# A fusion transformer on one Trainium2 core: the experts' down product as three float32r products, with its weights split block by block

## The chip, the cores and the metric

The kernel runs on one core of one Trainium2 chip. The time is the device time of one execution in microseconds (us), and of several executions the median. The core has five engines with queues of their own: TensorE (PE, matrix products; its weight loads are listed apart as PEld), VectorE (DVE), ScalarE (ACT), GpSimd (POOL) and SyncE (SP, which here only starts transfers). Engines run side by side and wait for each other by semaphores.

## The reference

Images of 3 x 96 x 96 become 36 patch rows and one class row each, texts of 77 tokens pass through four gated convolution layers with a decaying state, and both are joined to 32 sequences of 114 rows of 256 numbers. One attention layer with a Laplacian score follows, and then a layer of 8 experts, of which each row takes its 2 best:

```python
h = h + attn(layernorm(h), ...)
x = layernorm(h)
logits = einsum('bsd,ed->bse', x, w_router)
top_vals, top_idx = top_k(logits, 2);  rw = softmax(top_vals)
gate = einsum('bsd,efd->ebsf', x, w_gate)        # 8 experts, 512 hidden columns
up = einsum('bsd,efd->ebsf', x, w_up)
y = einsum('ebsf,edf->bsed', silu(gate) * up, w_down)
out = sum(rw * take(y, top_idx))
h = h + normalised(out) * ln_gamma + ln_beta
```

## The kernel before

**Stages.** Patch and token embedding, 32 text steps (4 layers of 8 groups), the attention over 8 groups of 4 sequences with the routing of the group before in its shadow, the split of the experts' weights, the experts, and the last normalisation. The order of the work on each engine is written out by hand; nothing reorders it.

**float32r halves.** A plain float32 product takes PE several passes. Most products here are made of three float32r products: a number is cut into an upper half (ACT copies it into a float32r tile) and a lower half (the number minus its upper half), and upper x upper, upper x lower and lower x upper are added up in PSUM. The experts' gate weights and half of their up weights are kept so for all 8 experts (wg_hi, wg_lo, wu_hi, wu_lo). The down weights (wd_s, 4 chunks of 128 hidden rows, each with 8 experts x 256 columns) stay plain float32.

**The experts.** The routing has placed each row at its two experts' places in a table in memory (xrows). The table is worked off in 64 blocks of 128 rows that have one expert each; its number stands in expert_i. For block j:

- SP loads the rows into one of two buffers x_g (load_block, line 719) when block j-2 has been turned and its targets have been read.
- PE turns them (turn_block, line 1560); ACT copies them to x_hi and x_raw (turn, lines 1010 and 1012), DVE makes x_lo (lower_x, line 2087).
- PE makes gate (lines 1570 and 1573) and up (lines 1578 and 1579, the last a plain float32 product); ACT applies Silu to the gate into f_sg (gate, line 1017); DVE multiplies by up into f_h (hidden, line 2066).
- DVE reads from the rows' extra columns where each result row goes and with what weight (destinations, lines 2072 to 2076).
- PE turns f_h (turn_hidden, line 1585), DVE copies it to f_ht (hidden_turned, line 2082), and PE makes the down product (down, line 1593): one plain float32 product for each of 4 chunks, of the turned hidden rows and 256 weight columns of this expert, which PE finds by an expert number that it loads into a register just ahead of it.
- ACT scales the result (back_half, line 1024), and POOL adds it to the rows of the result in memory, row by row (send, line 1217); it waits for the send before to land.

PE's order in a step (expert_step) is gate and up of block j, the turn of block j+1, the down product of block j-1, the turn of j's hidden rows. ACT's is gate(j), turn(j+1), back_half(j-1). DVE's is hidden(j), lower_x(j+1), destinations(j), hidden_turned(j), and on every second block the addition of the last normalisation's bias to one sequence (add_bias, line 2092).

**Attention roots.** Two normalisations lie in an attention step g: that of the group g+2 ahead of the attention (norm_ahead) and that of the group g-1 ahead of the router (routed_scale). DVE gathers mean and variance, POOL adds epsilon (line 1168) and takes the power -1/2 (line 1170) on 114 x 4 numbers for each, and DVE makes the bias from them (norm_bias, routed_bias). POOL's order in a step is five sends of routed rows of group g-3 (line 1188), the root for g+2, the root for g-1, and three sends.

Of the kernel before, what the change touches and what calls it, by code (L numbers as in the profile page):

```python
# [13 lines left out]
P = 128  # L14
BATCH, TXT, PATCHES = 32, 77, 36
SEQ = 1 + PATCHES + TXT
D = 256
# [166 lines left out]
def build(nc, patches, patches_tail, tokens, tok_w, tok_b, cls, pos_enc, tok_emb, pos_emb, w_in, w_b, w_c, w_out,  # L184
          small, ln_gb, wqk, wv, bv, rel_bias, w_gate, w_up, w_down, ffn_gb, consts, out):
    ctx = ExitStack()
    with ctx:
# [10 lines left out]

        cst = sb("cst", [P, CONSTS])
# [5 lines left out]
        expert_no = cst[0:SEQ, C_EXP:C_EXP + EXPERTS]  # L205
        bias_t = sb("bias_t", [SEQ, SEQ])
# [6 lines left out]
        minus_half = sb("minus_half", [P, GB])  # L213
# [10 lines left out]
        a_mv = sb("a_mv", [SEQ, GB, 2])  # L224
        a_rs = sb("a_rs", [SEQ, 2, GB])
# [12 lines left out]
        arena_b = sb("arena_b", [P, 8928])  # L238
# [93 lines left out]
        WD_COLS = EXPERTS * D  # L332
# [11 lines left out]
        m_mv = part(arena_a, GB * 2, rows=SEQ).rearrange("p (k s) -> p k s", k=GB)  # L344
        m_rs = part(arena_a, GB * 2, rows=SEQ).rearrange("p (s k) -> p s k", s=2)
# [19 lines left out]
        LAST_LAG = 3  # L365
        SENT_FIRST = 5
# [35 lines left out]
        SETS_AT = GB * D + DC * GS + 2 * GS + GB * D + 2 * GS  # L402
# [17 lines left out]
        at[0] = SETS_AT + WD_COLS  # L420
        f_sg = part(arena_b, FFN)
        f_h = part(arena_b, FFN)
        f_ht = [part(arena_b, FFN).rearrange("p (c t) -> p c t", c=FC) for _ in range(2)]
# [52 lines left out]
        a_bn, a_var, m_bn, m_var, m_seq = sem("a_bn"), sem("a_var"), sem("m_bn"), sem("m_var"), sem("m_seq")  # L476
        a_stats, a_rstd, a_norm = sem("a_stats"), sem("a_rstd"), sem("a_norm")
# [5 lines left out]
        m_stats, m_rstd, m_norm, m_tr, m_trc = sem("m_stats"), sem("m_rstd"), sem("m_norm"), sem("m_tr"), sem("m_trc")  # L483
# [10 lines left out]
        f_hm, f_htc, f_dm, f_yc, f_dest, f_sign = sem("f_hm"), sem("f_htc"), sem("f_dm"), sem("f_yc"), sem("f_dest"), sem("f_sign")  # L494
# [244 lines left out]
        def _(act):  # L739
# [274 lines left out]
            def gate(j):  # L1014
                act.wait_ge(f_gm, j + 1)
                wait(act, f_hh, j)
                act.activation(f_sg, bank[0][:, :], ACT.Silu).then_inc(f_silu, 1)  # L1017

            def back_half(j, m):
                k = m % 2  # L1020
                act.wait_ge(f_dm, j + 1)
# [12 lines left out]
            turn(1, 1)  # L1034
            for j in range(1, DEST_SETS):
                expert_step(j, j)
# [23 lines left out]
        def _(pool):  # L1060
# [105 lines left out]
            def rsqrt(mv_, rs, stats_sem, count, chain, rstd_sem):  # L1166
                pool.wait_ge(stats_sem, count)
                v = chain.inc(pool.tensor_scalar(rs[:, 1, :], mv_[:, :, 1], EPS, None, ALU.add))
                chain.wait(v)
                pool.tensor_tensor(rs[:, 0, :], rs[:, 1, :], minus_half[0:SEQ, 0:GB], ALU.pow).then_inc(rstd_sem, 1)  # L1170

            def norm_ahead(g):
                wait(pool, a_norm, g)
                rsqrt(a_mv, a_rs, a_stats, g + 1, Chain(pool, a_var, 1, g), a_rstd)

            def routed_scale(g):
                wait(pool, m_norm, g)
                rsqrt(m_mv, m_rs, m_stats, g + 1, Chain(pool, m_var, 1, g), m_rstd)
# [62 lines left out]
        def _(pe):  # L1241
# [339 lines left out]
            def turn_hidden(j, k):  # L1581
                pe.wait_ge(f_hh, j + 1)
                wait(pe, f_htc, j)
# [35 lines left out]
        def _(dve):  # L1619
# [277 lines left out]
            def norm_bias(g):  # L1897
                dve.wait_ge(a_rstd, g + 1)
# [35 lines left out]
            def routed_bias(g):  # L1934
                dve.wait_ge(m_rstd, g + 1)
# [158 lines left out]
            def expert_step(j, m, pair, last=False):  # L2094
# [121 lines left out]
```

## Time and profile before

| | |
|---|---|
| median of 3 runs | 1105.52 us (1104.97 to 1109.91) |
| profiled execution, its own time | 1109.44 us |
| its span, first to last instruction | 1106.7 us |
| mean granted clock of PE | 0.938 of full speed |
| busy: PE, PEld | 958.9 us (87%), 827.1 us (75%) |
| busy: DVE, ACT, POOL | 747.5 us (68%), 600.1 us (54%), 600.4 us (54%) |
| chain that ended last, by engine | PE 68%, POOL 8%, DVE 7%, DMA 5%, issue 5%, ACT 4%, SP's queue 2% |
| costliest line in the chain of the experts | L1593, 10% of the span |

A row of the page or of the trace names the source line, the engine, the operation, and what it writes and reads by the program's tiles. Parts of the two big work areas all bear the names arena_a and arena_b. The chain of waits is followed back from the last instruction: at each step to what released it, or to the instruction before it on its engine. "x8" behind a piece says how many instructions were joined. PE's records overlap each other, so that the distance of two starts, and not a record's length, is what a pass costs.

### The profile page before, as it was taken

To read this page: it belongs to the slowest core of one execution; us is meant where nothing else is said; L and a number is where in the kernel's file an instruction comes from. 1 tells how busy PE (TensorE), PEld (TensorE's weight loads), DVE (VectorE), ACT (ScalarE), POOL (GpSimd) and SP (SyncE) were. 2 spreads that over 40 slices of the span, in tenths; PEclk is the share of its full clock that TensorE was granted. 3 is DMA by queue.
4 is the path that set the end of the run, shared out by engine and by line. 5 is a ranking of instruction groups with operands and counts; after the bars stand their busy time and mean duration, and the time that the engine had idled before them with its cause. 6 is when DMAs were issued, how large, how long until landed. Compare 5 with 4: busy or idle time off the path is not lost.

```text
span 1106.7 us, 20271 instructions
## 1 busy us (share of the span) xinstructions
PE 958.9 (87%) x5678; PEld 827.1 (75%) x5679; DVE 747.5 (68%) x1955; ACT 600.1 (54%) x1340; POOL 600.4 (54%) x642
## 2 busy tenths in 40 slices
PE   5887999999999999998998951699999999999910
PEld 4677998999999999997666641577777777777710
DVE  1566999999999999998687757244444444444447
ACT  0466877878788878665787752122222322222224
POOL 4534887678767876897537768122222222222236
PEclk8998999999999999999999965799999999999965
DMA  9451001000100000011277245123323333333264
GB/s 276 139 153 58 1 1 67 2 1 1 68 1 1 2 25 1 25 59 56 58 235 230 60 139 175 36 45 48 49 48 48 50 48 48 48 48 48 43 150 135
DMA packets 54749, 75.46 MB, mean 68 GB/s; under 512 B 9366, under 2 KB 46996, under 8 KB 52630
## 3 DMA queue, kind: packets, MB, share of 16 engines
q1 hardware_dynamic: 32926, 49.47, 14.8%
q0 software_dynamic: 16640, 18.53, 10.2%
q10 hardware_dynamic: 5112, 6.59, 2.2%
q8 instruction: 34, 0.56, 0.2%
q14 instruction: 37, 0.30, 0.1%
HBM read 45.38 MB, written 29.14 MB: 67 GB/s over the span
## 4 chain that ended last, share of the span: by engine, by line
PE 68%; POOL 8%; DVE 7%; DMA 5%; issue 5%; ACT 4%; SPq 2%; POOLq 0%; ACTq 0%; DVEq 0%
PE bank L1278 16%; PE bank L1593 10%; PE bank L1342 8%; PE bank L1570 6%; PE bank L1579 5%; PE bank L1578 4%; POOL xrows L1188 3%; PE bank L1573 3%; PE bank L1585 2%; DMA xtok<-in_tok_emb,tokens_s 2%; PE bank L1326 2%; SPq L551 1%; POOL xtok L1067 1%; PE bank L1327 1%; PE bank L1337 1%
## 5 line engine op out<-in xcount | busy, mean ns | idle before, releaser
L1217 POOL DMA_INDIRECT yrows<-arena_a,dest_i x64 | 99.2, 1550 | 268.8 <-ACT arena_a L1024 258.0
L1747 DVE SCALAR_TENSOR_TENSOR arena_b<-bank,sml,arena_b 128x304 f32<-128x304 f32 (+2 forms) x384 | 194.2, 522 | 14.9 <-ACT arena_b L793 11.9
L1278 PE MATMUL bank<-xt_hi,w_hi 128*128 128x308 f32 x512 | 163.4, 319 | 5.7 <-DVE arena_b L1747 4.2
L1278 PE MATMUL bank<-x_low,w_hi 128*128 128x308 f32 x512 | 157.8, 308 | 0.0
L1278 PE MATMUL bank<-xt_hi,w_lo 128*128 128x308 f32 x512 | 157.3, 307 | 0.0
L2066 DVE TENSOR_TENSOR arena_b<-bank,arena_b 128x512 f32<-128x512 f32 x64 | 44.3, 692 | 140.8 <-PE bank L1579 76.9
L1105 POOL TENSOR_TENSOR u_halves<-arena_b,u_halves 128x308 fp32r<-128x308 f32 x128 | 107.1, 851 | 36.6 <-ACT arena_b L805 36.5
L1099 POOL TENSOR_TENSOR y_lo<-arena_b,y_hi 128x308 fp32r<-128x308 f32 x128 | 109.0, 862 | 32.7 <-ACT y_hi L817 32.5
L1278 PEld LDWEIGHTS bank<-xt_hi,w_hi 128*128 128x128 f32 x512 | 98.1, 192 | 9.6 <-DVE arena_b L1747 7.5
L1593 PE MATMUL bank<-arena_b 128*128 x384 | 98.4, 392 | 2.0 <-issue 1.0
L1278 PEld LDWEIGHTS bank<-xt_hi,w_lo 128*128 128x128 f32 x512 | 98.5, 192 | 0.0
L1278 PEld LDWEIGHTS bank<-x_low,w_hi 128*128 128x128 f32 x512 | 97.9, 191 | 0.0
L1188 POOL DMA_INDIRECT xrows<-arena_b,slot_i x64 | 77.8, 1215 | 33.8 <-issue 23.0
L1017 ACT ACTIVATE arena_b<-bank 128x512 f32<-128x512 f32 x64 | 38.3, 598 | 86.1 <-PE bank L1573 86.1
L793 ACT ACTIVATE arena_b<-bank,sml 128x308 f32<-128x308 f32 x128 | 76.8, 600 | 11.3 <-PE bank L1278 5.1
L2082 DVE COPY arena_b<-bank 128x512 f32<-128x512 f32 x64 | 44.2, 691 | 56.7 <-PE bank L1585 56.7
L1342 PE MATMUL bank<-w_hi,y_hi 128*128 128x256 f32 (+1 forms) x320 | 82.3, 284 | 0.0
L1342 PE MATMUL bank<-w_lo,y_hi 128*128 128x256 f32 (+1 forms) x320 | 81.7, 282 | 0.0
L1024 ACT ACTIVATE arena_a<-bank,row_wt 128x256 f32<-128x256 f32 x64 | 30.3, 474 | 93.8 <-PE bank L1593 93.8
L1593 PEld LDWEIGHTS bank<-arena_b 128*128 128x128 f32 x384 | 67.8, 189 | 16.2 <-issue 6.9
L1755 DVE SCALAR_TENSOR_TENSOR bank<-arena_b,sml,bank 128x308 f32<-128x308 f32 x128 | 68.2, 534 | 13.7 <-PE bank L1327 13.0
L1010 ACT ACTIVATE x_hi<-bank 128x256 fp32r<-128x256 f32 x64 | 24.5, 383 | 96.1 <-PE bank L1560 96.1
(210 smaller groups left out, 2559.8 us busy)
## 6 DMA issues: line engine op xcount, KB each, us to landing
arena_b<-xrows SPq DMA_DIRECT2D x64, 129.5 KB, 2.1
wg_raw<-in_w_gate SPq DMA_DIRECT2D x4, 1024.0 KB, 7.9
yrows<-arena_b SPq DMA_DIRECT2D x1, 3648.0 KB, 18.3
h_all<-seq SPq DMA_DIRECT2D x8, 448.0 KB
w_raw<-in_w_in SPq DMA_DIRECT2D x3, 1024.0 KB, 4.9
arena_b<-in_w_down SPq DMA_DIRECT2D x3, 1024.0 KB, 8.8
wu_raw<-in_w_up SPq DMA_DIRECT2D x2, 1024.0 KB, 8.3
wu_s<-in_w_up SPq DMA_DIRECT2D x2, 1024.0 KB, 7.5
```

What stands on the lines that cost most here:

```text
L793: act.activation(u[s % 2][:, c, :], x_bank(c)[:, 0:GT], ACT.Identity, bias=SML(W_CB + s // GROUPS * FC + c), scale=conv_w(s // GROUPS, c, ...
L1099: pool.tensor_tensor(y_half(y_lo, s, c), y_full[:, c, :], y_half(y_hi, s, c).bitcast(F32), ALU.subtract)\
L1105: pool.tensor_tensor(u_halves[s % 2][:, 1, c, :], u[s % 2][:, c, :], u_halves[s % 2][:, 0, c, :].bitcast(F32), ALU.subtract).then_inc(pool ...
L1188: pool.indirect_dma_start(xrows, bass.IndirectOffsetOnAxis(ap=to, axis=0), a_x[g % ROW_SETS][:, b, :], None).then_inc(x_sent[g % ROW_SETS] ...
L1217: pool.indirect_dma_start(yrows, bass.IndirectOffsetOnAxis(ap=dest_i[:, m:m + 1], axis=0), f_y[m % 2], None, compute_op=ALU.add).then_inc( ...
L1278: mm = pe.matmul(out_, in_half(w, layer, d, slice(c * P, (c + 1) * P)), x[:, d, :], start=(k == 0), stop=(k == len(pairs) - 1))
L1342: return pe.matmul(out_tile(j), y[:, c, PAIR_AT[j]:PAIR_AT[j] + PAIR_ROWS[j]], out_half(w, s // GROUPS, c), start=False, stop=stop, skip_g ...
L1570: pe.matmul(bank[0][:, :], x_hi[:, k, d, :], w[:, d, cols], start=(d == 0 and w is wg_hi), stop=False)
L1579: pe.matmul(bank[1][:, :], x_raw[k], wu_s[:, cols], start=False, stop=True).then_inc(f_um, 1)
L1593: mm = pe.matmul(bank[4 + k][:, 0:D], f_ht[k][:, c, :], wd_s[c][:, bass.ds(e * D, D)], start=(c == 0), stop=(c == FC - 1))
L1747: dve.scalar_tensor_tensor(acc[:, :, back_:TXT], x[:, :, 0:TXT - back_], conv_w(s // GROUPS, c, tap), acc[:, :, back_:TXT], ALU.mult, ALU. ...
L1755: dve.scalar_tensor_tensor(y1, u[s % 2][:, c, :], SML(W_D + s // GROUPS * FC + c), y1, ALU.mult, ALU.add)\
```

## The change

In the experts, the down product is made of float32r halves. Neither the turned hidden rows nor the down weights are kept in halves for all experts: for each block ACT copies its expert's 256 columns of each chunk to an upper half (upper_down) and DVE subtracts for the lower half (lower_down), into one buffer for each chunk, as soon as the product of the block before has read this chunk. Four new waits of PE (wd_lower, one for each chunk) and four of ACT (f_dm, now counted by chunks) go with it. The turned hidden rows are cut likewise: ACT copies them from PSUM (upper_hidden), DVE subtracts (lower_hidden, in the place of hidden_turned). ACT and DVE load the expert's number into registers, PE's down product does so no longer. Silu writes to f_h, and DVE's product is made in place there. DVE reads the targets of block j+1 instead of block j in step j. The new buffers lie over memory that the attention has used.

In the attention, the means, variances and roots of both normalisations lie side by side, and in the steps that have both POOL takes them in one addition and one power on 114 x 8 numbers (both_scales), counted by one semaphore.

```diff
@@ scalar
             def gate(j):
                 act.wait_ge(f_gm, j + 1)
-                wait(act, f_hh, j)
-                act.activation(f_sg, bank[0][:, :], ACT.Silu).then_inc(f_silu, 1)
+                wait(act, f_hm, j)
+                act.activation(f_h, bank[0][:, :], ACT.Silu).then_inc(f_silu, 1)
+
+            def upper_down(j):
+                e = act.value_load(expert_i[0:1, bass.ds(j, 1)], min_val=0, max_val=EXPERTS - 1)
+                for c in range(FC):
+                    wait(act, f_dm, (j - 1) * FC + c + 1)
+                    act.activation(wd_half[c][:, 0, :], wd_s[c][:, bass.ds(e * D, D)], ACT.Copy).then_inc(wd_upper, 1)
+
+            def upper_hidden(j):
+                act.wait_ge(f_hm, j + 1)
+                wait(act, f_dm, j * FC)
+                act.activation(ht_hi[:, :, :], bank[3][:, :].rearrange("p (c t) -> p c t", c=FC), ACT.Copy)\
+                    .then_inc(ht_upper, 1)
...
             def expert_step(j, m):
                 gate(j)
                 turn(j + 1, 1 - m % 2)
+                upper_down(j)
                 back_half(j - 1, (m - 1) % DEST_SETS)
+                upper_hidden(j)
 
             act.wait_ge(tbl_ready, 2)
+            act.wait_ge(ld_ffn, 16 * (len(FFN_PIECES) + FC))
             turn(0, 0)
+            upper_down(0)
             gate(0)
             turn(1, 1)
+            upper_hidden(0)
...
             gate(BLOCKS - 1)
+            upper_down(BLOCKS - 1)
             back_half(BLOCKS - 2, DEST_SETS - 2)
+            upper_hidden(BLOCKS - 1)
             back_half(BLOCKS - 1, DEST_SETS - 1)
@@ gpsimd
+            def rsqrt(which, turn_):
+                mv_, rs = both_mv[:, which, :], both_rs[:, :, which]
+                pool.tensor_scalar(rs[:, 1, :], mv_[:, :, 1], EPS, None, ALU.add).then_inc(b_var, 1)
+                pool.wait_ge(b_var, turn_ + 1)
+                return pool.tensor_tensor(rs[:, 0, :], rs[:, 1, :], minus_half[0:SEQ, which], ALU.pow)
...
+            def both_scales(ahead, routed):
+                wait(pool, a_norm, ahead)
+                pool.wait_ge(a_stats, ahead + 1)
+                wait(pool, m_norm, routed)
+                pool.wait_ge(m_stats, routed + 1)
+                rsqrt(slice(0, 2 * GB), ahead).then_inc(rstd_done, 1)
...
                 if has(g - 3):
                     send_rows(g - 3, 0, SENT_FIRST)
-                if has(g + 2):
+                if g == 0:
                     norm_ahead(g + 2)
-                if g == 0:
                     pool.memset(padbuf[:, :], 0.0).then_inc(pad_zero, 1)
-                if has(g - 1):
+                elif has(g + 2):
+                    both_scales(g + 2, g - 1)
+                elif has(g - 1):
                     routed_scale(g - 1)
@@ tensor
             def turn_hidden(j, k):
                 pe.wait_ge(f_hh, j + 1)
-                wait(pe, f_htc, j)
+                wait(pe, ht_lower, j)
...
             def down(j, k):
-                e = pe.value_load(expert_i[0:1, bass.ds(j, 1)], min_val=0, max_val=EXPERTS - 1)
-                pe.wait_ge(f_htc, j + 1)
+                pe.wait_ge(ht_lower, j + 1)
                 wait(pe, f_yc, j - 1)
                 for c in range(FC):
-                    mm = pe.matmul(bank[4 + k][:, 0:D], f_ht[k][:, c, :], wd_s[c][:, bass.ds(e * D, D)], start=(c == 0),
-                                   stop=(c == FC - 1))
-                mm.then_inc(f_dm, 1)
+                    pe.wait_ge(wd_lower, j * FC + c + 1)
+                    pe.matmul(bank[4 + k][:, 0:D], ht_hi[:, c, :], wd_half[c][:, 0, :], start=(c == 0), stop=False)
+                    pe.matmul(bank[4 + k][:, 0:D], ht_hi[:, c, :], wd_half[c][:, 1, :], start=False, stop=False)
+                    pe.matmul(bank[4 + k][:, 0:D], ht_lo[:, c, :], wd_half[c][:, 0, :], start=False, stop=(c == FC - 1))\
+                        .then_inc(f_dm, 1)
@@ vector
             def norm_bias(g):
-                dve.wait_ge(a_rstd, g + 1)
+                dve.wait_ge(rstd_done, g + 1)
...
             def routed_bias(g):
-                dve.wait_ge(m_rstd, g + 1)
+                dve.wait_ge(rstd_done, ROUTED_AFTER + g + 1)
...
             def hidden(j, k):
                 dve.wait_ge(f_silu, j + 1)
                 dve.wait_ge(f_um, j + 1)
-                wait(dve, f_hm, j)
-                dve.tensor_tensor(f_h, bank[1][:, :], f_sg, ALU.mult).then_inc(f_hh, 1)
+                dve.tensor_tensor(f_h, bank[1][:, :], f_h, ALU.mult).then_inc(f_hh, 1)
+
+            def lower_down(j):
+                e = dve.value_load(expert_i[0:1, bass.ds(j, 1)], min_val=0, max_val=EXPERTS - 1)
+                for c in range(FC):
+                    dve.wait_ge(wd_upper, j * FC + c + 1)
+                    dve.tensor_tensor(wd_half[c][:, 1, :], wd_s[c][:, bass.ds(e * D, D)], wd_half[c][:, 0, :].bitcast(F32),
+                                      ALU.subtract).then_inc(wd_lower, 1)
...
-            def hidden_turned(j, k):
-                dve.wait_ge(f_hm, j + 1)
-                wait(dve, f_dm, j - 1)
-                dve.tensor_copy(f_ht[k], bank[3][:, :].rearrange("p (c t) -> p c t", c=FC)).then_inc(f_htc, 1)
+            def lower_hidden(j):
+                dve.wait_ge(ht_upper, j + 1)
+                dve.tensor_tensor(ht_lo[:, :, :], bank[3][:, :].rearrange("p (c t) -> p c t", c=FC),
+                                  ht_hi[:, :, :].bitcast(F32), ALU.subtract).then_inc(ht_lower, 1)
...
                 hidden(j, k)
                 if not last:
                     lower_x(j + 1, 1 - k)
-                destinations(j, k, m)
-                hidden_turned(j, k)
+                    destinations(j + 1, 1 - k, (m + 1) % DEST_SETS)
+                lower_down(j)
                 if k == 1:
                     add_bias(pair)
+                lower_hidden(j)
...
             lower_x(0, 0)
+            destinations(0, 0, 0)
```

## Rows read from the trace of the kernel before

**Rows 1.** Stretch of the experts: us, PE, PEld, DVE, ACT, POOL busy, PEclk, DMA, GB/s.
```profile
730.00:1040.00 310.00, 309.83 (x1409) 235.91 (x1409) 133.06 (x365) 91.54 (x225) 87.88 (x57) 1.00 0.31 48
```

**Rows 2.** Chain of waits from 760 to 1040 us, shares by line.
```profile
by line: PE bank L1593 34.0%; PE bank L1570 17.7%; PE bank L1579 15.6%; PE bank L1578 12.5%; PE bank L1573 8.4%; PE bank L1585 8.0%; PE bank L1560 4.0%; issue 0.1%
```

**Rows 3.** Chain of waits, two down products: start us, us, what.
```profile
1040.97 1.86 PE bank L1593 x8
...
1046.43 1.78 PE bank L1593 x8
```

**Rows 4.** Chain of waits at the end of the text layers, the out product.
```profile
527.71 3.68 PE bank L1342 x30
```

**Rows 5.** The out product's line: duration ns min/median/max, first and last start us, forms.
```profile
L1342 PEld LDWEIGHTS bank<-w_hi,y_hi x320: 167/188/334, 82.9 to 529.8; 128*128 128x128 f32 x128, 128*104 128x104 f32 x32
```

**Rows 6.** Groups by line, 730 to 1040 us: busy us, mean ns | idle before, releaser.
```profile
L2066 DVE TENSOR_TENSOR arena_b<-bank,arena_b 128x512 f32<-128x512 f32 x56 | 38.7, 692 | 120.7 <-PE bank L1579 65.4 <-ACT arena_b L1017 31.4 <-issue 23.8
L1017 ACT ACTIVATE arena_b<-bank 128x512 f32<-128x512 f32 x57 | 34.1, 598 | 73.7 <-PE bank L1573 73.7
L1024 ACT ACTIVATE arena_a<-bank,row_wt 128x256 f32<-128x256 f32 x56 | 26.5, 474 | 79.5 <-PE bank L1593 79.5
L2092 DVE TENSOR_TENSOR h_all<-h_all,arena_a 114x256 f32 x28 | 11.6, 416 | 0.0
```

**Rows 7.** The text layers' upper half on ACT, its line, columns as in rows 5.
```profile
L817 ACT ACTIVATE y_hi<-arena_b x128: 446/462/467, 77.9 to 528.8; 128x308 fp32r<-128x308 f32 x128
```

**Rows 8.** Timeline of one step: start us, us, engine, line, operation, tiles.
```profile
864.77 1.56 PE L1593 MATMUL bank<-arena_b 128*128 x6
...
865.25 0.27 ACT L1012 ACTIVATE arena_a<-bank 128x128 f32<-128x128 f32 x1
...
866.19 0.21 DVE L2076 TENSOR_SCALAR row_wt<-arena_b,row_sign 128x1 f32<-128x1 f32 x1
```

**Rows 9.** Chain of waits at the start of the experts, 690 to 735 us.
```profile
709.98 1.99 PE bank L1593 x8
...
717.09 0.04 SPq L718
...
717.74 0.04 SPq L719
...
717.88 2.81 DMA arena_b<-xrows
...
721.83 1.99 PE bank L1593 x8
```

**Rows 10.** Chain of waits at the end of the experts: the last two scatters.
```profile
1054.63 3.82 DMA yrows<-arena_a,dest_i
...
1059.21 3.78 DMA yrows<-arena_a,dest_i
```

**Rows 11.** Chain of waits after the attention, sends of routed rows.
```profile
664.75 2.27 POOL xrows L1188
...
667.32 1.90 POOL xrows L1188
...
671.72 1.12 POOL xrows L1188
```

**Rows 12.** Groups by line, 655 to 690 us, columns as in rows 6.
```profile
L1880 DVE TENSOR_TENSOR wg_lo<-wg_raw,wg_hi 128x2048 fp32r<-128x2048 f32 x4 | 9.0, 2287 | 0.0
```

**Rows 13.** Chain of waits in the attention, POOL's two roots.
```profile
578.54 0.30 POOL a_rs L1168
...
580.30 1.05 POOL arena_a L1170
```

**Rows 14.** Groups by line on POOL, 500 to 690 us, columns as in rows 6.
```profile
L1094 POOL TENSOR_TENSOR arena_b<-arena_b,minus_half 128x3 f32<-128x3 f32 x3 | 2.6, 879 | 0.3
```

More of the change, by code:

```diff
@@ L196, in build @@
         yrows = nc.dram_tensor("yrows", (YROWS, D), F32, kind="Internal").ap()
+        with ExitStack() as const_memory:
+            const_memory.enter_context(nc.sbuf_tensor("cst_kept", [P, C_TRI], F32))
+            wd_half_c = const_memory.enter_context(nc.sbuf_tensor("wd_half_c", [P, 2, D], F32R))
+        assert C_TRI + 2 * D == C_BUCKET + P
         cst = sb("cst", [P, CONSTS])
@@ L205, in build @@
         expert_no = cst[0:SEQ, C_EXP:C_EXP + EXPERTS]
+        with ExitStack() as score_memory:
+            wd_half_a = [score_memory.enter_context(nc.sbuf_tensor(f"wd_half_a{k}", [P, 2, D], F32R)) for k in range(2)]
+        assert 4 * D <= 4 * SEQ + 2 * D + SEQ
         bias_t = sb("bias_t", [SEQ, SEQ])
@@ L212, in build @@
         warm = sb("warm", [1, 2])
-        minus_half = sb("minus_half", [P, GB])
+        minus_half = sb("minus_half", [P, 2 * GB])
         tab_s = sb("tab_s", [SEQ, 32])
@@ L223, in build @@
         a_st = sb("a_st", [SEQ, GB, 6])
-        a_mv = sb("a_mv", [SEQ, GB, 2])
-        a_rs = sb("a_rs", [SEQ, 2, GB])
+        both_mv = sb("both_mv", [SEQ, 2 * GB, 2])[:, :, :]
+        both_rs = sb("both_rs", [SEQ, 2, 2 * GB])[:, :, :]
+        a_mv, m_mv = both_mv[:, 0:GB, :], both_mv[:, GB:2 * GB, :]
+        a_rs, m_rs = both_rs[:, :, 0:GB], both_rs[:, :, GB:2 * GB]
         row_wt = sb("row_wt", [P, DEST_SETS])
@@ L235, in build @@
         at = [0]
-        arena_b = sb("arena_b", [P, 8928])
+        SETS_AT = GB * D + DC * GS + 2 * GS + GB * D + 2 * GS
+        WD_COLS = EXPERTS * D
+        ARENA_B = 8928
+        with ExitStack() as hidden_memory:
+            hidden_memory.enter_context(nc.sbuf_tensor("sets_kept", [P, SETS_AT + WD_COLS], F32))
+            wd_half_b = hidden_memory.enter_context(nc.sbuf_tensor("wd_half_b", [P, 2, D], F32R))
+            ht_hi = hidden_memory.enter_context(nc.sbuf_tensor("ht_hi", [P, FC, P], F32R))
+            ht_lo = hidden_memory.enter_context(nc.sbuf_tensor("ht_lo", [P, FC, P], F32R))
+        HIDDEN_COLS = 2 * D + 2 * FC * P
+        wd_half = (*wd_half_a, wd_half_b, wd_half_c)
+        arena_b = sb("arena_b", [P, ARENA_B])
         at[0] = 0
@@ L343, in build @@
         m_st = part(arena_a, GB * 6, rows=SEQ).rearrange("p (k s) -> p k s", k=GB)
-        m_mv = part(arena_a, GB * 2, rows=SEQ).rearrange("p (k s) -> p k s", k=GB)
-        m_rs = part(arena_a, GB * 2, rows=SEQ).rearrange("p (s k) -> p s k", s=2)
         lg = part(arena_a, GB * 8, rows=SEQ).rearrange("p (k e) -> p k e", k=GB)
@@ L365, in build @@
         LAST_LAG = 3
+        ROUTED_AFTER = 3
         SENT_FIRST = 5
@@ L419, in build @@
         assert at[0] <= SETS_AT
-        at[0] = SETS_AT + WD_COLS
-        f_sg = part(arena_b, FFN)
+        at[0] = SETS_AT + WD_COLS + HIDDEN_COLS
         f_h = part(arena_b, FFN)
-        f_ht = [part(arena_b, FFN).rearrange("p (c t) -> p c t", c=FC) for _ in range(2)]
         at[0] = in_experts
@@ L493, in build @@
         f_tr, f_trc, f_gm, f_um, f_silu, f_hh = sem("f_tr"), sem("f_trc"), sem("f_gm"), sem("f_um"), sem("f_silu"), sem("f_hh")
-        f_hm, f_htc, f_dm, f_yc, f_dest, f_sign = sem("f_hm"), sem("f_htc"), sem("f_dm"), sem("f_yc"), sem("f_dest"), sem("f_sign")
+        f_hm, f_dm, f_yc, f_dest, f_sign = sem("f_hm"), sem("f_dm"), sem("f_yc"), sem("f_dest"), sem("f_sign")
+        ht_upper, ht_lower, wd_upper, wd_lower = sem("ht_upper"), sem("ht_lower"), sem("wd_upper"), sem("wd_lower")
         y_sent = [sem(f"y_sent{k}") for k in range(2)]
@@ L1164, in text_step @@
                     lower_input(i + 2, 1)
[L1166 to L1170, printed above, removed]
+            def rsqrt(which, turn_):
[3 more added lines that the diff above has]
+                return pool.tensor_tensor(rs[:, 0, :], rs[:, 1, :], minus_half[0:SEQ, which], ALU.pow)
             def norm_ahead(g):
                 wait(pool, a_norm, g)
-                rsqrt(a_mv, a_rs, a_stats, g + 1, Chain(pool, a_var, 1, g), a_rstd)
+                pool.wait_ge(a_stats, g + 1)
+                rsqrt(slice(0, GB), g).then_inc(rstd_done, 1)
             def routed_scale(g):
                 wait(pool, m_norm, g)
-                rsqrt(m_mv, m_rs, m_stats, g + 1, Chain(pool, m_var, 1, g), m_rstd)
+                pool.wait_ge(m_stats, g + 1)
+                rsqrt(slice(GB, 2 * GB), ROUTED_AFTER + g).then_inc(rstd_done, 1)
+            def both_scales(ahead, routed):
[4 more added lines that the diff above has]
+                rsqrt(slice(0, 2 * GB), ahead).then_inc(rstd_done, 1)
             def send_rows(g, first, last):
```

10 lines of the change are left out of this document (4 added, 6 removed).

## The prediction

> **What bounds the kernel now.** I read the table of stretches first. From 730 to 1040 us, where the 64 blocks of the experts run, PE is busy 309.83 of 310 us at full clock, while DVE is busy 43%, ACT 30% and POOL 28% of it [rows 1]. Then the chain of waits for this stretch: all of it is PE's, 34.0% of 280 us on the down product's line alone [rows 2]. The reader should see that nothing but PE sets the time there, so that a change is worth what it takes off PE's step, as long as no other engine takes over.
>
> One step runs from one down product to the next: 1040.97 to 1046.43, 5.46 us [rows 3]; the mean is (1046.43 - 721.83) / 59 = 5.50, from block 2's down product to block 61's [rows 3, 9]. The down product's share is 0.34 x 5.50 = 1.87 us. It is 8 PE passes (4 chunks of plain float32, two records each); where they run without a gap they take 1.78 us [rows 3], so about 0.09 us a step is a gap. By the code PE's queue loads the expert's number there, between the two turns of the next block and the first pass.
>
> **The down product.** It becomes 12 float32r passes of 256 columns. The kernel has such passes already, in the text layers' out product (one chunk's weights loaded for each pass, waits among them): 30 took 3.68 us, 0.123 each [rows 4]. So 12 x 0.123 = 1.47 us instead of 1.87: 0.40 us less a step. Bounds: if the gap of 0.09 us stays (other waits take the place of the expert's number), 1.78 - 1.47 = 0.31; if a gap of the same order before the first pass closes too, 0.46. The far bound is a weight load that isn't hidden: 188 ns [rows 5] x 12 = 2.26 us, 0.39 us slower; but the 0.123 us between passes in rows 4, each with such a load, excludes that. I take 0.40.
>
> The value load, its address arithmetic and the moving operand's register leave PE; ACT and DVE take them.
>
> **What must fit beside PE.** The new step is 5.50 - 0.40 = 5.10 us. Count from T, the first pass of down(j-1). ACT gets four chunk copies, SBUF to SBUF, 256 columns. The nearest row is such a copy of 308 columns at 0.462 [rows 7]; 512 columns out of PSUM took 0.598 [rows 6], which is (0.598 - 0.462) / 204 = 0.0007 a column, so 256 columns some 0.43. I take that, with 0.60 (the 512 columns) as the far upper end. DVE gets four subtractions of 256 columns with both inputs in SBUF: 0.416 by the residual's addition [rows 6]. The hidden rows' split costs ACT a 512-column copy (0.598) and DVE a 512-column operation (0.692) in place of the copy of the same size.
>
> ACT: its second copy of the block's input ends at T + 0.75 (865.25 + 0.27 against 864.77) [rows 8]. The expert's number then takes 0.65 us, as on SP's queue, 717.09 to 717.74 [rows 9]; ACT has no such row, and part of it may hide under the copies, so 0 to 0.65. Four copies: T + 3.12. The chunk waits (pass 3, 6, 9 and 12 of down(j-1), the last at T + 1.47) are over before each copy's turn comes. The scaled result of j-1 (0.474) ends at T + 3.59, the hidden rows' upper half at T + 4.19. What is queued behind these waits on ACT is the next block's Silu, whose gate passes follow on down(j-1), four turns and six passes of 512 columns; it is wanted for a product that DVE makes only after the up passes, at the end of the step. So ACT adds 4 x 0.43 + 0.60 + 0.65 = 3.0 us to the 30% of 5.50 that it has [rows 1]: 4.6 of 5.10.
>
> DVE: the targets end at T + 1.63 [rows 8], at the same place in the step as before, but for the block after. Expert's number 0.65: T + 2.28. Four subtractions: T + 3.96. On every second block the residual's addition, 0.42: T + 4.38. Then the lower half, 0.69, which for the upper half's sake begins no sooner than T + 4.25: T + 4.94, or T + 5.07 on every second block. Down(j) wants it at T + 5.10. This count puts nothing on top of anything else, so there is between 0 and some 0.5 us of room: the tightest point of the change, and the reason for two of the rivals.
>
> **Targets a block ahead.** They free an input buffer a block earlier, so the row load is no longer issued inside the step that precedes its use. At the start that load is on the chain: 2.81 us of DMA between 717.88 and 720.69, and two steps from 709.98 to 721.83 take 11.85 us where 2 x 5.50 = 11.0 are due [rows 9]. I count 0.9 us gained once. Later in the loop PE has no idle time to give back for it [rows 1].
>
> **Sum for the experts.** Of 63 step intervals the last 59 run alike: 59 x 0.40 = 23.6 us. Of the four at the start three have a down product: 3 x 0.40 = 1.2, and 0.9 for the load. Block 0's copies run under the six passes of its gate product. At the end ACT makes block 63's copies ahead of block 62's result: 0.2 us later, while the last result waits for the scatter before it in either version. Together 25.5 us.
>
> **Attention roots in one power.** POOL has two pairs in a step, an addition and a power, from 578.54 to 581.35: 2.81 us, and DVE's reciprocal waits for the end of them [rows 13]. A power of 4 columns takes 1.05 us, one of 3 columns 0.879 [rows 13, 14]: 0.17 a column, so 8 columns about 1.72, between 1.05 (no growth) and 2.10 (in proportion). One pair is then some 2.1 us: 0.7 less in each of the two steps where the chain runs through POOL, 1.4 us. In the first two merged steps POOL waits for DVE's statistics instead, and the routed root comes 0.67 later, of which I let half through: 0.7 us lost. Net 0.7 gained, between 2.8 gained and 1.3 lost. The root a_rs for the group ahead is wanted only a step later, so that its added wait for the routed statistics costs nothing.
>
> **Total:** 25.5 + 0.7 = 26.2 us. The profiled execution took 1109.44 us (span 1106.7), 3.9 above the median of 1105.52; against the profiled one the sum gives 1083.2, against the median **1079.3 us**, which I forecast. With the down term at 0.31 to 0.46 (18 to 27 us over the 59) and the bounds of the roots it is 1073 to 1087.
>
> **Rivals.**
>
> A, the scatter takes over. POOL sends each block's rows only when those before have landed. Where both are ready, two sends stand 1059.21 - 1054.63 = 4.58 us apart [rows 10]: 0.5 us under the new step. A send of another kind took 2.27 us in place of 1.12 and the next 1.90 [rows 11], while DVE ran subtractions of 2.29 us with two SBUF inputs [rows 12]. With 0.78 to 1.15 added the distance would be 5.36 to 5.73: 59 x 0.14 = 8 us gained to 59 x 0.23 = 14 lost, 1096 to 1118 with the 1.6 us of start and roots. Against it: the subtractions here are 0.42 us long, so a send that waits for the end of one loses 0.42 at most (5.00, still under 5.10), and they end at T + 3.96 while the send can't start before the scaled result at T + 3.59, when at most the last of them runs. Chance 0.08.
>
> The Trainium skill ("SBUF — State Buffer", SBUF: two separate sides) says that a VectorE operation with two SBUF inputs and a GpSimd operation that reads SBUF take a shared port pair for a whole instruction, the other fully blocked. Rows 11 agree in that sends grew; as each lost less than one subtraction of 2.29 us, though these stood in a row, it waited for one of them and not for the run. If the run of four blocked it, the distance would be 4.58 + 4 x 0.42 = 6.26 and the kernel slower by some 45 us.
>
> B, slower: ACT's queue holds the upper half back. It stands behind four copies and the scaled result. At 0.60 a copy it ends at T + 0.75 + 0.65 + 2.4 + 0.47 + 0.60 = 4.87, the lower half with a hand-over at T + 5.66: the step is 5.66 and the time 1105.5 + 59 x 0.16 - 0.9 - 0.7 = about 1113. It decides from some 0.55 us a copy on. For it speaks that ACT has no row of a copy whose input stands in a register; against it that 308 columns took 0.462 [rows 7]. Chance 0.05.
>
> C, the same hand-over, but only part of it: DVE's 0.65 for the number and its two extra waits make the step 5.3 us. 59 x 0.20 = 12 us, with the 1.6 us of start and roots 1092. Chance 0.09.
>
> D, PE's own gain fails because weight loads stay visible among chunk waits: the step stays at 5.50, 1104 with the rest. Rows 4 speak against. Chance 0.02.
>
> **How the numbers follow.** Forecast 0.76, A 0.08, B 0.05, C 0.09, D 0.02. Faster by over 0.5% (about what can be told from no change here, 1100 us) are the forecast, C and a good third of A: 0.88. Within 0.5%: D and a part of A, 0.05. Slower: B and the last part of A, 0.07. The range takes in C: 1070 to 1096.
>
> **What would show it.** The down line at 12 passes of about 0.12 us in each step, gate products 5.1 us apart, PE still busy without a break, the chain all PE. The upper half of the hidden rows ending some 4 us after the down product's start, and the lower half before the next one's. Sends still 1.55 us long, POOL idle before them for ACT. No DMA on the chain near 718. A power of 8 columns near 1.7 us. The forecast is wrong if PE's first down pass waits for the lower hidden half or a weight chunk, or if POOL's wait turns from ACT to its own landing.

## The result, and the profile after

The changed kernel took 1094.18 us (median of 4 runs, 1092.06 to 1096.14) against 1107.65 of the kernel before beside it (4 runs, 1104.97 to 1109.91): ratio 0.9886, 95% interval 0.9857 to 0.9915. It is faster, and by some 13 us, about half of the 26.2 that the prediction summed up.

Profile against profile the span fell by 16.8 us, from 1106.7 to 1089.9. Cut at PE's gate products: up to the first one 2.3 us; four intervals at the start 2.7; the 59 intervals after them 11.2, from a mean of 5.498 us to 5.308; the rest behind the last one 0.6. The 59 steps were to give 23.6. So the loss stands in the step itself, and the views below look for it there.

The table of stretches (after; us, PE, PEld, DVE, ACT, POOL busy, PEclk, DMA, GB/s) answers [rows 1]:

```profile
730.00:1020.00 290.00, 283.84 (x1582) 225.85 (x1582) 203.85 (x574) 182.42 (x492) 92.04 (x55) 1.00 0.31 50
```

PE is idle for 6.2 of 290 us, where it had 0.17 of 310. DVE and ACT have taken over what was forecast for them and are far from full (70% and 63%). The chain from 760 to 1020 us by line, after, answers [rows 2]:

```profile
by line: PE bank L1614 20.8%; PE bank L1623 16.2%; PE bank L1622 12.9%; PE bank L1637 9.0%; PE bank L1639 9.0%; PE bank L1638 9.0%; PE bank L1617 8.6%; PE bank L1629 8.2%; PE bank L1604 4.1%; issue 2.1%
```

Times the mean step, the three down lines (L1637 to L1639) are 0.27 x 5.308 = 1.43 us, where the old line had 1.87: 0.44 less, where 0.40 was forecast. The gate line (L1614) and "issue" together are 0.229 x 5.308 = 1.22, where L1570 and issue had 0.178 x 5.50 = 0.98: 0.24 more. The down product gave what it should, and more than half of that is lost ahead of the next gate product. The list of waits from 760 to 1000 us (after: engine, line, what it waited for; us, times, longest) names the same place, with no such entry in the kernel before:

```profile
PEld bank L1614 <- issue: 10.2, 22, 0.5
PE bank L1614 <- issue: 5.1, 22, 0.3
```

22 times in 45 steps: every second one. The chain of one such step (after; start us, us, what; down, turn of the hidden rows, gate):

```profile
860.60 0.12 PE bank L1637
...
861.54 0.12 PE bank L1639
...
861.66 0.12 PE bank L1637
...
862.02 0.44 PE bank L1629 x4
862.46 0.27 issue
862.73 1.19 PE bank L1614 x4
...
868.03 1.04 PE bank L1614 x4
```

Passes stand 0.12 us apart, and then 0.27 us pass in which PE waits for nothing but its own queue, and its first gate pass comes late on top. The next gate product, 5.3 us on in the chain, has no such gap. Read from first gate passes, steps alternate between 5.11 and 5.50 us. PE's loop has two steps in a turn.

The views leave out register and branch instructions. The trace has records of them, and those of PE's queue at that place are (start us, operation, us, line; the weight loads of the passes before are left out):

```
861.327 COMPARE_BRANCH 0.207 L1654
861.592 FUSED_REGOPS 0.068 L1654
861.719 TENSOR_LOAD 0.317 L1608
862.094 FUSED_REGOPS 0.151 L1608
862.303 SEQ_ASSERT 0.018 L1608
862.426 ALU_OP 0.036 L1610
862.522 EVENT_SEMAPHORE 0.051 L110
862.628 FUSED_REGOPS 0.046 L1614
862.723 LDWEIGHTS 0.186 L1614
```

That is the turn of the loop, then the load of the expert's number for the gate weights, then its address: 1.40 us from the branch to the gate's first weight load. Counted over the stretch, it is 1.33 to 1.40 us at 23 turns after and 1.33 to 1.47 at 22 turns before, so the change made nothing there slower. What changed is the cover. Between branch and gate load PE starts 7 weight loads and 8 products at all turns after, and at most turns before (6 to 8 and 7 to 9). Before, these were four passes of 0.216 us and four turns of 0.11: 1.30 us. After, they are four of 0.12 and four of 0.11: 0.92. The queue works 1.33, so 0.41 us stay bare, and 5.50 - 5.11 is 0.39.

The distance from the first turn of the hidden rows to the next gate pass shows the same without any modelled end. Its means over the steps of blocks 12 to 55 are 0.42 us with a turn of the loop in between and 0.36 without one before, 0.83 and 0.44 after. So the steps without a turn lose something too, 0.08 us; there only the number load stands at that place.

The Trainium skill (Advanced Engine Details and Errata, Sequencer and Instruction Queues) says that engine instructions are queued ahead of the engine while control instructions run in the sequencer itself. The records agree with that order; the depth of 64 that the page lists for TensorE (Engine Queue Depths) is not the lead seen here, which is 15 instructions; whether the queue could hold more is not shown.

Other engines, after. The timeline of that step (start us, us, engine, line, operation, tiles, [idle before <- releaser]) answers [rows 8]:

```profile
860.35 0.37 PE L1637 MATMUL bank<-wd_half_a,ht_hi 128*128 128x256 f32 x1
...
861.42 0.73 ACT L1038 ACTIVATE wd_half_a<-arena_b 128x256 fp32r x2 [0.23 <-PE bank L1639]
...
862.36 0.40 ACT L1038 ACTIVATE wd_half_c<-arena_a 128x256 fp32r x1
...
863.02 0.59 ACT L1043 ACTIVATE ht_hi<-bank 128x512 fp32r<-128x512 f32 x1
...
864.11 0.68 DVE L2132 TENSOR_TENSOR ht_lo<-bank,ht_hi 128x512 fp32r<-128x512 f32 x1
...
865.91 0.36 PE L1637 MATMUL bank<-wd_half_a,ht_hi 128*128 128x256 f32 x1
```

The upper half of the hidden rows ends 3.26 us after the down product's start, the lower half 4.44 after, and PE wants it 5.56 after: over a microsecond of room. The sends, as groups by line on POOL over the experts (busy us, mean ns | idle before), first the kernel before from 730 to 1040 us:

```profile
L1217 POOL DMA_INDIRECT yrows<-arena_a,dest_i x57 | 88.1, 1546 | 225.4 <-ACT arena_a L1024 225.4
```

and after, from 730 to 1020:

```profile
L1261 POOL DMA_INDIRECT yrows<-arena_a,dest_i x55 | 92.1, 1675 | 200.4 <-ACT arena_a L1051 181.8 <-DMA yrows<-arena_a,dest_i 18.6
```

A send takes 0.13 us longer, and POOL still waits for ACT most of the time. In 18.6 of its 200.4 idle us it waits for its own send to land, one of the two signs that the prediction had named against itself; the chain from 760 to 1020 us does not run through it. From the first gate product to 722 us no transfer of rows is on the chain any more; after's gate products there, answering [rows 9]:

```profile
709.03 0.93 PE bank L1614 x4
...
714.04 1.14 PE bank L1614 x4
...
719.25 1.02 PE bank L1614 x4
```

And the power of 8 columns on POOL's chain in the attention, answering [rows 13]:

```profile
579.63 1.69 POOL both_rs L1204
```

### The profile page after: what moved, and what is told of

Its sections match the earlier page's. It is cut to its first block, busy times and chain, and to the rows that moved or that the text cites. A ratio compares the mean times of both kernels' runs of the same rounds, so it can differ in the third digit from the quotient of the medians.

```text
span 1089.9 us, 22572 instructions
## 1 busy us (share of the span) xinstructions
PE 935.9 (86%) x5934; PEld 820.3 (75%) x5935; DVE 834.5 (77%) x2212; ACT 710.9 (65%) x1661; POOL 603.1 (55%) x632
## 4 chain that ended last, share of the span: by engine, by line
PE 68%; DVE 8%; POOL 8%; DMA 6%; issue 5%; ACT 3%; SPq 2%; POOLq 0%; DVEq 0%; ACTq 0%
PE bank L1322 16%; PE bank L1386 8%; PE bank L1614 6%; PE bank L1623 5%; PE bank L1622 4%; PE bank L1637 3%; PE bank L1639 3%; PE bank L1617 3%; PE bank L1638 3%; POOL xrows L1231 2%; PE bank L1629 2%; DMA xtok<-in_tok_emb,tokens_s 2%; PE bank L1370 2%; SPq L566 1%; DMA yrows<-arena_a,dest_i 1%
## 5 line engine op out<-in xcount | busy, mean ns | idle before, releaser
L1261 POOL DMA_INDIRECT yrows<-arena_a,dest_i x64 | 106.6, 1665 | 247.7 <-ACT arena_a L1051 208.8
L2116 DVE TENSOR_TENSOR wd_half_a<-arena_b,wd_half_a 128x256 fp32r<-128x256 f32 x128 | 48.7, 422 | 43.6 <-ACT wd_half_b L1038 21.8
L832 ACT ACTIVATE y_hi<-arena_b 128x308 fp32r<-128x308 f32 x128 | 58.7, 459 | 21.8 <-DVE arena_b L1808 18.2
L826 ACT ACTIVATE arena_b<-bank 128x308 f32<-128x308 f32 x128 | 53.9, 421 | 28.6 <-PE bank L1322 28.3
L1623 PE MATMUL bank<-wu_s,arena_a 128*128 x128 | 65.3, 591 | 0.0
L1614 PE MATMUL bank<-wg_hi,x_hi 128*128 x128 | 57.3, 448 | 7.5 <-issue 6.9
```

What stands on the lines that cost most here:

```text
L832: act.activation(y_half(y_hi, s, c), y_full[:, c, :], ACT.Copy).then_inc(act_y, 1)
L1261: pool.indirect_dma_start(yrows, bass.IndirectOffsetOnAxis(ap=dest_i[:, m:m + 1], axis=0), f_y[m % 2], None, compute_op=ALU.add).then_inc( ...
L1614: pe.matmul(bank[0][:, :], x_hi[:, k, d, :], w[:, d, cols], start=(d == 0 and w is wg_hi), stop=False)
L1623: pe.matmul(bank[1][:, :], x_raw[k], wu_s[:, cols], start=False, stop=True).then_inc(f_um, 1)
```

## The experiments

The queue theory, after the views above: PE's queue reaches the loop's turn and the number load with a lead of some 15 instructions; the shorter passes made that lead shorter in time, and both are bare ahead of the gate product. The DVE theory, its rival: DVE (or ACT) hands something over late on every second block, where the residual's addition stands on DVE. All experiments are measured against the kernel before on the same chip.

**1. PE's loop with four steps in a turn.**

```diff
-            with pe.Fori(1, BLOCKS // 2 - 1) as pair:
-                expert_step(pair * 2 + 1, 1, pair + 1)
-                expert_step(pair * 2 + 2, 0, pair + 1)
+            with pe.Fori(1, BLOCKS // 4) as four:
+                for m in range(4):
+                    expert_step(four * 4 + (m - 1), (m + 1) % 2, four * 2 + m // 2)
```

> PE's loop over the blocks holds four steps instead of two; nothing else differs from the changed kernel. There the steps alternate between 5.11 and 5.50 us. Queue theory: PE's own queue spends 0.39 us more on the turn of the loop and the expert's number that follows than the short passes cover, so the long step comes once in four: mean (3 x 5.11 + 5.50) / 4 = 5.21 instead of 5.31, 59 x 0.10 = 6 us less than the changed kernel, about 1088. Rival, DVE theory: the long step is the one in which DVE adds the bias to a sequence (every second block, 0.42 us): the steps go on alternating, 1094.

Measured: 1089.13 us (1088.29 to 1091.64), ratio 0.984 (0.9783 to 0.9896). The mean step is 5.254, between the two expectations, so by its time alone this run decides nothing. Behind the first one, the steps with a turn take 5.38 to 5.45 us; but those two blocks on, without a turn, take about 5.41 too, so that the long steps still come at every second block, as the DVE theory had it. The records of PE's number load tell the two kinds apart: in the long steps without a turn it is 0.60 to 0.65 us long (0.629 at 869.78, 0.304 at 875.21), and 0.30 in the others. It stands at the same bare place, and 0.3 us more there make a step 0.3 us longer. So the records fit the queue theory, with a second cause at its place; what sets the DVE theory aside is the next run. What makes a number load twice as long in these steps I did not settle.

**2. The loop cut behind the up product, and the number of the next block's expert loaded there.** The queue then meets both behind the long passes of gate and up.

```diff
-            def gate_up(j, k):
+            def expert_cols(j):
...
-                cols = bass.ds(e * FFN, FFN)
+                return bass.ds(e * FFN, FFN)
+
+            def gate_up(j, k, cols):
...
-                gate_up(j, k)
+                cols = expert_cols(j + 1)
...
+                gate_up(j + 1, 1 - k, cols)
```

> PE's order of work is the same, but its loop is cut at another place: a turn of the loop ends behind the up product, and the number of the next block's expert is loaded there, ahead of the turn of the next block, instead of behind the turned hidden rows. Queue theory: at that place the passes that stand in PE's queue are long (0.23 and 0.43 us), so that the loop's turn and the number are covered: all steps near 5.1 us, 59 x 0.20 = 12 us less than the changed kernel, about 1082. Rival, DVE theory: the alternation stays, 1094. Third possibility: the pause only moves to the new place (PE idle ahead of the turn of the block or of the down product) and the steps stay at 5.3.

Measured: 1076.01 us (1074.57 to 1076.47), ratio 0.9711 (0.9657 to 0.9766): faster than both kernels, and 18 us under the changed one. Expected were 12 us: the other 6 are the number load in the steps without a turn, which the expectation had left out (experiment 4 prices it). The alternation is gone; every one of the 59 steps but one of 5.24 is 5.01 us. The table of stretches of this kernel:

```profile
730.00:1005.00 275.00, 275.00 (x1590) 224.72 (x1588) 204.26 (x576) 182.99 (x494) 90.79 (x55) 1.00 0.32 52
```

and its chain from 760 to 1005 us:

```profile
by line: PE bank L1616 18.6%; PE bank L1625 17.2%; PE bank L1624 13.6%; PE bank L1641 9.4%; PE bank L1640 9.4%; PE bank L1639 9.4%; PE bank L1619 9.3%; PE bank L1631 8.7%; PE bank L1604 4.4%
```

PE has no idle time and the chain no "issue"; the gate line is back to 0.186 x 5.013 = 0.93 us. DVE and ACT do the same work in a step 0.3 us shorter, the residual's addition still on every second block, which excludes the DVE theory.

**3. The same cut in the kernel before** (the edit of experiment 2, on the old code).

> The kernel before the change, with the same cut of PE's loop as in the run above it; the down product stays plain float32 and loads its own number. Queue theory: there the long float32 passes (0.216 us) had covered the loop's turn, and what little was left open is some 0.05 us a step ahead of the gate: 0 to 5 us less than the kernel before, 1102 to 1107. If the same 12 us come off here, the loss was in the kernel before as well and the change has not uncovered it.

Measured: 1110.14 us (1108.38 to 1112.21), ratio 1.0013 (0.999 to 1.0037). The edit alone gains nothing before the change, where 0 to 5 us were expected. The list of waits of this kernel says what happened instead:

```profile
PEld bank L1595 <- issue: 7.7, 23, 0.5
```

Here the old down product (L1595) loads a number of its own, and the turn now stands ahead of that load: the bare place moved, with steps of mostly 5.33 and 5.7 us. So this run shows that the edit alone is worth nothing, and not that the old edge cost nothing; for that stand the distances given above: 0.42 us with a turn and 0.36 without, against 0.35 in every step of experiment 2. By these the old edge cost some 0.03 us a step, and turn and number load in the change 0.28.

**4. The cut of experiment 2, but the number loaded just ahead of the gate product, as in the change.**

```diff
-                cols = expert_cols(j + 1)
...
-                gate_up(j + 1, 1 - k, cols)
+                gate_up(j + 1, 1 - k, expert_cols(j + 1))
```

> The loop on PE is cut behind the up product as in the rotated kernel, but the expert's number of a block is again loaded just ahead of its gate product. Queue theory (a turn of the loop and a number load are exposed where PE's queue comes to them right behind short passes, and hidden where it comes to them behind the long passes of gate and up): the turn is hidden, the number is not, so every step is the same length, no more alternation, about 5.11 us (the shorter of the two steps of the changed kernel), and the time is 59 x 0.10 = 6 us above the rotated kernel, 1082 us. If only the place of the number counted, the steps would still alternate, 5.0 and 5.4, near 1088. If only the turn counted, the steps would be 5.01 and the time 1076.

Measured: 1083.11 us (1081.16 to 1084.42), ratio 0.9786 (0.9758 to 0.9813). All steps are alike, their mean 5.116. This parts the loss: 5.308 - 5.116 = 0.19 us a step is the turn (0.39 on every second), 5.116 - 5.017 = 0.10 the number. PE's busy time does not show the latter:

```profile
730.00:1005.00 275.00, 275.00 (x1557) 222.14 (x1557) 200.06 (x563) 179.33 (x484) 89.12 (x54) 1.00 0.33 51
```

PE "busy" all the time, at a step 0.10 longer than in experiment 2: products' ends are modelled, so a short gap is covered by the record before it. The chain's share of the gate line (20.2% of 5.116, 1.03 us, against 0.93) does show it.

**5. Targets in the block's own step again, in the changed kernel.**

```diff
-                    destinations(j + 1, 1 - k, (m + 1) % DEST_SETS)
+                destinations(j, k, m)
...
-            destinations(0, 0, 0)
```

> The changed kernel with the targets read in their own block's step again, so that a block's row load is issued one step later. If the load (0.8 us on SP's queue and 2.1 to 2.8 of transfer behind the targets) is what the step ahead covers: PE waits for rows ahead of each turn of a block, the targets ending at T + 1.6 to 1.9 and the rows landing near T + 4.9 where 4.9 is wanted, so 0 to 0.4 us a step, 1094 to 1115, and the stall of 1 us at the start of the experts is back. If it covers nothing in the loop: 1 us more than the changed kernel.

Measured: 1095.74 us (1092.26 to 1098.5), ratio 0.9885 (0.9824 to 0.9946): no difference that can be told. The mean step is 5.311, the same. In the profile the first four intervals take 22.6 us against 21.7, and 0.9 us is what was forecast, but that is luck: 0.7 of it lies in the first interval (7.13 against 6.40), where no transfer of rows is on the chain. There PE's clock differs. In both kernels the granted clock is at its lower level (0.50, 1.2 GHz) when the gate products begin; in the changed kernel PE was busy for 0.7 of the 7.4 us before. It rises 3.1 us behind the first gate pass in the changed kernel, and 4.7 us behind it here. The chain's up products of block 0 (lines 1622 and 1623) show it, first in the changed kernel:

```profile
700.28 0.85 PE bank L1622 x3
701.13 0.88 PE bank L1623 x2
```

and then in this one:

```profile
703.97 1.28 PE bank L1622 x3
705.25 1.17 PE bank L1623 x2
```

In the fourth interval, where the row load stood on the chain of the kernel before (6.51 us), this kernel has 5.25 against 5.09. The load itself took 2.01 us there, from 718.94 to 720.95, and not 2.81.

**6. The same edit in the kernel of experiment 2.**

> The rotated kernel with the targets of a block made in the block's own step and not a block ahead. In the changed kernel this made no difference at a step of 5.3 us. At 5.01 us the same work of VectorE has 0.3 us less room. Theory that the targets ahead only pay where the step is short: the row load lands some tenths of a microsecond after PE or the scatters want it, 0.05 to 0.2 us a step, 1079 to 1088 us. Rival, that VectorE has room enough at 5.01 us too: the same 1076 us within 1 us, and the first steps after the start are the only ones that are longer, 1077.

Measured: 1078.5 us (1077.78 to 1079.27), ratio 0.9744 (0.9719 to 0.9769): 2.5 us above experiment 2, between the expectations; the two ran on different chips, and the intervals of their ratios overlap. The profile is clearer: the mean step is 5.032 against 5.017. The row load is now what the turn of the input waits for last:

```profile
PEld bank L1604 <- DMA arena_b<-xrows: 22.9, 48, 0.6
```

In experiment 2 this line waits about as long, 25.4 us in all, for "issue" alone: the load arrives last here, but only just. So in the loop the targets ahead pay only where the step is short, and little: 0.015 us a step, 0.9 us in all. At the start the row load is on the chain here, with 2.58 us from 715.48, and the fourth interval is 5.59 us against 5.01.

**7. Two roots again in the attention, in the kernel of experiment 2.**

```diff
-                rsqrt(slice(0, GB), g).then_inc(rstd_done, 1)
+                rsqrt(slice(0, GB), ahead_at(g) - 1).then_inc(rstd_done, 1)
...
-                elif has(g + 2):
-                    both_scales(g + 2, g - 1)
-                elif has(g - 1):
+                if has(g - 1):
```

> The rotated kernel with the two roots of a group in two powers of four columns, as before the change. My sum gave the one power of eight columns 0.7 us over the whole of attention: 1076.7 us against 1076.0. Rival: the earlier first gate product of the changed kernel (2.25 us in the two profiles) is all of the roots: 1078.3 us. Third reading: the roots are beside the chain, and nothing moves.

Measured: 1079.21 us (1075.71 to 1081.96), ratio 0.9741 (0.9713 to 0.9769). The median is 3.2 us above experiment 2, but the ranges overlap, and the profiles say why the median misleads: in this one the text layers, which the edit doesn't touch, already run 3.1 us late. POOL's third text power from the end (of 32, one for each text step) and last attention power here:

```profile
510.57 0.88 POOL L1129 TENSOR_TENSOR arena_b<-arena_b,minus_half 128x3 f32<-128x3 f32 x1
...
659.74 1.05 POOL L1205 TENSOR_TENSOR both_rs<-both_rs,minus_half 114x4 f32<-114x4 f32 x1
```

and in experiment 2:

```profile
507.49 0.88 POOL L1128 TENSOR_TENSOR arena_b<-arena_b,minus_half 128x3 f32<-128x3 f32 x1
...
654.98 1.06 POOL L1204 TENSOR_TENSOR both_rs<-both_rs,minus_half 114x4 f32<-114x4 f32 x1
```

From one to the other it is 149.2 us with two roots and 147.5 with one. Over all ten profiles: 149.2 to 149.7 in the three with two roots (the kernel before among them), 147.5 to 149.0 in the seven with one, means 149.4 and 148.1. From the last text power, which stands beside the attention's first roots, it is 122.8 to 124.3 and 122.1 to 123.6, means 123.7 and 122.7. The one power is worth some 1.0 to 1.2 us, with a spread of the same size.

**8. POOL's loop of sends ended 12 blocks earlier, in the kernel of experiment 2.**

```diff
-            with pool.Fori(1, BLOCKS // DEST_SETS) as four:
+            with pool.Fori(1, BLOCKS // DEST_SETS - 3) as four:
...
+            for j in range(BLOCKS - 3 * DEST_SETS, BLOCKS):
+                m = j % DEST_SETS
+                send(j, m, j // DEST_SETS * (16 * DEST_SETS // 2) + 16 * ((m + 1) // 2))
```

> The rotated kernel with GpSimd's loop of scatter sends ended 12 blocks earlier and the last 12 sends written out. Theory: what GpSimd does where its loop ends (6.4 us between two sends, before and after the change) pushes the last scatters back to their own floor of 4.2 to 4.8 us each, and the row load behind them; with the end of the loop 12 blocks from the last there is time to catch up, and the time falls by 0.9 to 1.4 us, to about 1075 us. Rival: the last scatters are bound by the transfers themselves and nothing moves, 1076 us. Against both: fetching 12 written-out sends costs GpSimd more than the loop's end, 1077 to 1080 us.

Measured: 1076.51 us (1074.96 to 1078.45), ratio 0.9724 (0.9701 to 0.9747): nothing moved. My theory of the late send fell. It is still the fourth from the end, though the loop's end is now 12 sends ahead of the last (timeline of POOL in this run):

```profile
1008.43 1.69 POOL L1261 DMA_INDIRECT yrows<-arena_a,dest_i  x1 [3.19 <-ACT arena_a L1051]
1014.32 1.54 POOL L1261 DMA_INDIRECT yrows<-arena_a,dest_i  x1 [4.20 <-issue]
1019.12 1.55 POOL L1261 DMA_INDIRECT yrows<-arena_a,dest_i  x1 [3.26 <-DMA yrows<-arena_a,dest_i]
```

5.89 us lie between the first two, 5.90 in experiment 2, 6.43 in the kernel before. What holds this send stays open; it costs 0.9 us, and the change has no part in it.

## Why the prediction was wrong, point by point

**The step that failed** is the sum's: that a step loses all that the down product's passes lose, 5.50 - 0.40 = 5.10, with "PE still busy without a break, the chain all PE". I looked for what could take over on ACT, DVE and POOL, and priced the hand-overs. PE's own queue got one remark (the expert's number ahead of the old down product); the number load ahead of the gate product, which stayed, and the loop's turn got none and stood in the sum at nothing. They cost the changed kernel 0.29 us a step (5.308 against 5.017). Their price was in the trace of before: 1.33 to 1.47 us from branch to gate load, under 1.30 us of passes and turns. The cover was just used up, and the change took 0.38 us from it. With that term, known only from the runs, the sum is 59 x (0.48 - 0.29) = 11 us: the 0.48 is what a step gains once the place is covered (5.498 - 5.017), the 0.29 what the turn and the number cost in the change.

**The down product** was right, near the top of its bounds: 1.87 to 1.43 us by the chain's shares, 1.41 in experiment 2. Passes go 0.12 apart (0.123 forecast), the weight loads stay hidden, and the gap for the number is gone from there. By distances of starts (blocks 12 to 55) the passes gave 0.30 us (1.81 to 1.51), where 0.31 was forecast, and the gap ahead of them 0.14 (0.28 to 0.14), where the sum had 0.09.

**ACT and DVE** have more room than I counted. A copy costs 0.40 us but the next starts 0.31 after it, so the four take 1.34 instead of 1.72; the upper half ends at 3.26 us where I had 4.19, the lower at 4.44 where I had 4.94. Rivals B and C, which lived on that margin, did not occur; C's step of 5.3 us came out by another mechanism, and the mean of 5.308 alone would have passed for it.

**The scatter (A)** did not take over. Sends grew by 0.13 us, within the 0.42 that one subtraction could cost. They start while the last of the four subtractions runs (863.97 us in the step above, where it runs from 863.78 to 864.19), so a run of four never stood beside one. The Trainium skill's rule of the shared port pair ("SBUF — State Buffer", SBUF: two separate sides) fits this, but whether a run of four would have held a send back by 1.7 us is not shown. At 5.01 us POOL still waits for ACT: the floor of 4.5 to 4.6 us between sends was not reached before the tail.

**Targets ahead:** the stall near 718 us is gone, but that they are worth 0.9 us at the start is not shown. Undone, they cost 0.16 us at that place in experiment 5 and 0.6 in experiment 6: the stall of the kernel before came with a row load of 2.81 us, and the one there took 2.01 in experiment 5 and 2.58 in experiment 6. The four intervals at the start gave 2.7 us against 2.1, of which 0.2 are the clock's in the first one (6.64 to 6.40 us). **Roots:** the power of 8 columns took 1.69 us (1.72 forecast); net 1.0 to 1.2 us by the profiles against 0.7. Of the 2.3 us ahead of the first gate product, in the one pair of profiles, 1.6 lie in the text layers: their third power from the end comes at 505.7 to 510.9 us in the ten profiles, whatever the kernel.

## What to carry to other kernels

When passes get shorter, price what stands between them in the engine's own queue: loop turns, number loads and address arithmetic were covered here by a number of instructions queued ahead (15 with passes of 0.216 and of 0.12 us), and not by a time. Put loop edges and register loads behind the longest instructions of the step; here that one move was worth 18 us in the changed kernel, more than the change itself, and nothing in the kernel before. Where a step alternates with the loop's unrolling, look at the loop as well as at the engines; unrolling further did not part the two here, moving the loop's edge did.

## What was not expected of the hardware

- PE's queue was 7 weight loads and 8 products ahead of the engine at all turns after and at most turns before (15 of 22), though the passes take 0.12 us in the one and 0.216 in the other.
- Between 760 and 1000 us a number load into a register took 0.30 us on PE in most steps, but 0.60 to 0.65 in 12 of the 45 of experiment 1. On ACT it took 0.27 to 0.29 us in one half of the steps after the change and 0.44 to 0.59 in the other; in experiment 2 no load on PE, ACT or DVE took over 0.32. The Trainium skill (DMA: Bandwidth & Descriptors, Latency and other measured facts) has a floor of about 600 ns for such a load; the 0.30 us measured here are under it.
- The same text layers ran up to 5 us apart from one profile to another (505.7 to 510.9 us at their third power from the end), which is more than most single terms of this sum.
- The step in which the experts begin followed PE's clock: the first interval took 6.40 us where the granted clock stayed at its lower level for 3.1 us behind the first gate pass, 7.13 where for 4.7, and 7.49 in experiment 2, where for 5.4.
